# Writing out the loops over groups of units and over the last stage's batches on all engines

**Trace summary.** How to read it: one execution, slowest core, us unless ns; L and a number is a source line. 1 busy time by engine, 2 the same in 40 slices (tenths; PEclk the granted TensorE clock), 3 DMA queues, 4 the chain that set the end, 5 groups by cost and what they waited for, 6 DMA issues and landing times.

```text
span 1387.1 us, 39817 instructions
## 1 busy us (share of the span) xinstructions
PE 1228.3 (89%) x11184; PEld 1013.8 (73%) x11184; DVE 1222.8 (88%) x4922; ACT 1064.8 (77%) x3353; POOL 834.8 (60%) x889
## 2 busy tenths in 40 slices
PE   1599989898989899898989898989898999788897
PEld 1377878787878787777878787878787878666665
DVE  4899989898989999898989898989898988579996
ACT  4588878787878888787878686878787876568886
POOL 3677767676767677676767676767676754211110
PEclk9899999999999999999999999999999999989999
DMA  5201000002110000021100101111101000000000
GB/s 153 67 7 30 16 27 12 29 12 76 44 31 12 23 19 22 20 68 34 31 25 13 29 12 31 57 47 28 31 12 42 12 12 9 5 22 19 18 20 9
DMA packets 69117, 41.06 MB, mean 30 GB/s; under 512 B 14841, under 2 KB 63873, under 8 KB 68993
## 3 DMA queue, kind: packets, MB, share of 16 engines
q1 hardware_dynamic: 68992, 39.84, 10.1%
HBM read 23.29 MB, written 1.05 MB: 18 GB/s over the span
## 4 chain that ended last, share of the span: by engine, by line
issue 27%; DVE 24%; ACT 18%; PE 17%; POOL 3%; DVEq 1%; DMA 1%; ACTq 0%; SPq 0%; POOLq 0%
ACT prob L802 10%; DVE bias_acc L951 4%; PE M L582 3%; ACT relu_z L785 3%; PE O L552 3%; DVE score L998 3%; DVE qT L1123 3%; DVE hid L1073 3%; DVE st L1016 2%; PE M L628 2%; PE M L560 2%; PE L L689 1%; ACT probT L809 1%; ACT oT L814 1%; DVE rs L1025 1%
## 5 line engine op out<-in xcount | busy, mean ns | idle before, releaser
L802 ACT ACTIVATE prob<-score,nmax 128x128 f32<-128x128 f32 x1024 | 396.7, 390 | 182.7 <-DVE nmax L998 177.3
L1396 POOL TENSOR_TENSOR prob<-prob,rinv 128x512 f32<-128x512 f32 x256 | 293.9, 1148 | 234.0 <-DVE rinv L1006 231.9
L951 DVE SCALAR_TENSOR_TENSOR bias_acc<-relu_z,cst,bias_acc 128x512 f32<-128x512 f32 x370 | 339.7, 918 | 9.7 <-ACT relu_z L785 0.2
L785 ACT ACTIVATE relu_z<-dist_g,cst 128x512 f32<-128x512 f32 x386 | 294.9, 804 | 16.9 <-DMA cst<-cst_all 16.9
L998 DVE CUSTOM_DVE_ANT_0 score<-L,bias 128x128 f32<-128x128 f32 x1024 | 233.8, 282 | 4.2 <-PE L L528 1.5
L802 ACT ACTIVATION_READ_ACCUMULATOR prob<-score,nmax 128x1 f32 x1024 | 193.2, 189 | 0.0
L1391 POOL TENSOR_TENSOR sd<-mv,half 128x1 f32<-128x1 f32 x128 | 105.6, 825 | 120.4 <-DVE mv L1018 117.6
L538 PE MATMUL T<-ident,prob 128*128 128x128 f32 x1024 | 163.9, 284 | 4.7 <-POOL prob L1396 3.8
L552 PEld LDWEIGHTS O<-probT,v 128*64 128x64 f32 x2048 | 109.3, 136 | 62.0 <-issue 54.4
L582 PE MATMUL M<-wv,ctxT 128*128 128x512 f32 x256 | 147.0, 658 | 7.7 <-DVE hid L1073 5.1
L528 PE MATMUL L<-kT,qT 64*128 64x128 f32 x2048 | 149.6, 286 | 0.0
(11 more groups left out here) (134 smaller groups left out, 2226.7 us busy)
## 6 DMA issues: line engine op xcount, KB each, us to landing
dist_g<-in_fside_BxSxS SPq DMA_DIRECT2D x16, 256.0 KB, 2.7
mask_g<-in_mask_Bx1x1xS_ff SPq DMA_DIRECT2D x16, 256.0 KB, 3.5
ctxT<-ctxT_all SPq DMA_DIRECT2D x64, 64.0 KB, 1.9
xs<-x_all SPq DMA_DIRECT2D x64, 64.0 KB, 1.8
x_all<-xs SPq DMA_DIRECT2D x64, 64.0 KB, 1.9
wk<-in_L_xattn_Wk SPq DMA_DIRECT2D x4, 512.0 KB, 3.7
wv<-in_L_xattn_Wv SPq DMA_DIRECT2D x4, 512.0 KB, 4.3
wq<-in_L_xattn_Wq SPq DMA_DIRECT2D x4, 512.0 KB, 5.0
```

The costliest lines, as they stand in the source:

```text
L785: nc.scalar.activation(relu_z[:, z_slot(g, k), :], dist_g[:, :, :], ACT.Relu, bias=cst[:, C_BTH + k:C_BTH + k + 1], scale=cst[:, C_WTH + k ...
L802: last = nc.scalar.activation(prob[:, c, m, :], score[:, c, m, :], ACT.Exp, bias=nmax[:, c, m:m + 1], scale=-1.0, accum_out=rsum[:, c, m:m ...
L951: vec.scalar_tensor_tensor(out=bias_acc[:, :], in0=relu_z[:, z_slot(g, k), :], scalar=weight, in1=bias_acc[:, :], op0=ALU.mult, op1=ALU.ad ...
L1396: gp.tensor_tensor(prob[:, c, :, :], prob[:, c, :, :], rinv[:, c, :].rearrange("p (m o) -> p m o", o=1).broadcast_to([P, 4, P]), ALU.mult) ...
```

**Old kernel.**

| | us |
|---|---|
| median of 3 runs | 1383.88 (1382.38 to 1387.49) |
| the profiled execution, own time | 1388.81 |
| its span in the trace | 1387.1 |

**Task.**

```python
def _attention(x, src, dist, bias, Wq, Wk, Wv, Wo, Wth, bth, Wto, bto):
    q = jnp.einsum('bfd,dnh->bfnh', x, Wq) * H ** (-0.5)
    k = jnp.einsum('btd,dnh->btnh', src, Wk)
    v = jnp.einsum('btd,dnh->btnh', src, Wv)
    hbias = jax.nn.relu(dist[..., None] @ Wth + bth)
    qs_bias = (hbias @ Wto + bto)[..., 0]
    logits = jnp.einsum('btnh,bfnh->bnft', k, q)
    logits = logits + bias + qs_bias[:, None]
    w = jax.nn.softmax(logits, axis=-1)
    out = jnp.einsum('bnft,btnh->bfnh', w, v)
    return jnp.einsum('bfnh,nhd->bfd', out, Wo)
x = decoder_inputs
for i in range(L):                       # L = 4
    y = _attention(_norm(x), encoder_outputs, ...)
    x = x + y
    y = jax.nn.relu(_norm(x) @ Wf1[i] + bf1[i]) @ Wf2[i] + bf2[i]
    x = x + y
...
x = x + jnp.tanh(g_xattn[0]) * _L0_xattn_ref(_layernorm(x, axis=-1), ctx_1024, ...)
x = x + jnp.tanh(g_ffn[0]) * _L0_ffn_ref(_layernorm(x, axis=-1), ...)
```

**Modification.** Both hardware loops become Python loops, so that their bodies are emitted once per iteration, with constants where registers were: 14 groups of four steps and 2 groups of the last stage on every engine, and the middle groups of the first three layers on SyncE. Steps, operations, tiles and semaphores stay.

```diff
@@ walk
             for i in range(first, GROUP):
                 step(0, i)
-            with eng.Fori(1, groups - 1) as g:
+            for g in range(1, groups - 1):
                 for i in range(GROUP):
                     step(g, i)
@@ block.sync
                 else:
-                    with sp.Fori(1, GROUPS_PER_LAYER - 1) as gg:
+                    for gg in range(1, GROUPS_PER_LAYER - 1):
                         group(l, gg)
```

**Effect.** The edit saved 2.8% of the run time.

| | before | after |
|---|---|---|
| median | 1385.68 us (1382.38 to 1387.56, 4 runs) | 1347.70 us (1344.21 to 1348.06, 4 runs) |
| span of the profiled execution | 1387.1 us | 1346.0 us |

The ratio is 0.9723, with a 95% interval of 0.9695 to 0.975: 2.8% faster. The kernel before has a fourth run here, so its median is 1.8 us above the 1383.88 us that the prediction started from.

A forecast was written before the change was run, and what follows sets the result against it. VectorE was taken to set the pace, busy 65.56 of 72.00 us per group. 1383.9 - 47.6 (pauses) - 1 (last stage) + 4 (lost overlap or code fetching) = 1339.3, so 1339 us, range 1326 to 1357.

The forecast's parts named there:

- the steps inside a group: Inside the group loop: its steps are no longer than the straight ones of group 0, so nothing was counted.
- the last stages: Last stage's loop: one jump back, outputs 10.3 to 10.9 us apart without a pause of that size; 1 us gained.
- 13 pauses of VectorE at its own jump back: End of each group-loop iteration but the last: VectorE idles before rinv, 32.4 us together; the change removes this.
- The price of a pause: From bias to next group's first qT: 18.00 us behind a jump, 14.34 behind the entry; 13 x 3.66 = 47.6 us.
- a drained pipeline: After each jump back: other engines restart drained, so 47.6 us is lost rather than the bare 32.4 us idle.
- 4 us of reserve: Whole written-out kernel: 4 us set against the gain for lost overlap or fetching of the longer code.
- The rival: Straight code fetched from memory pauses VectorE 2.64 us in each of 56 written-out steps: 1484 us; chance of slower 0.05.

**Why the prediction was right, and which of its steps failed.**

The prediction was 1339 us, in 1326 to 1357. The kernel went from 1385.68 to 1347.70 us: the direction and the range held, and so did the cause that it named. Two terms of its sum did not, those for the steps inside a group and for the last stages, and its reason for one part of the price was wrong.

**Main cause: 13 pauses of VectorE at its own jump back.** The prediction said that VectorE stands still behind each jump back and that the other engines wait for it. This is shown. With VectorE alone in its loops, the other engines written out, 13 pauses of 31.1 us together came back and the kernel took 1375.3 us; with VectorE alone written out, the others in their loops, it took 1347.6 us, the whole gain. (The 1375.3 us are 8 us below the kernel before, mostly for a shorter step 1, told below.) With two groups in the body of VectorE's loop there were 6 jumps and 6 pauses, 14.6 us together.

**What the pause is.** The prediction left open why the jump costs. It is the code at the far top of the loop being brought in again, as these show together: a jump back over three instructions at the same place left no idle time over 0.53 us (1349.8 us); ScalarE, which jumps without a gap with one group in its body, paused 2.15 us at each of 6 jumps with two (1346.5 us, as others set the pace there); the instruction queue q14 carried 100 packets with VectorE in loops and 74 with VectorE written out, so the loop brought in its code over and over; and in each of the 13 pauses of the kernel before one packet of q14 starts 0.38 to 0.69 us after VectorE has stopped. The Trainium skill says under "Instruction fetch mechanics" of "Runtime: NRT & Kernel Launch" that a taken branch to code outside a window of two pages must fetch it before execution goes on; the traces agree, with pauses of 2.3 to 2.6 us for VectorE. How much code each engine keeps was not measured.

**The price of a pause: 47.6 us forecast, 49.6 us measured.** The prediction took 3.66 us for each jump, from the first loop iteration, which is entered without a jump back, against a later one, and the traces give 3.8. But it put the part above the idle time down to a drained pipeline. It is mostly TensorE's clock: TensorE idles 3.3 to 3.6 us while VectorE pauses, and the granted clock then falls from 2.4 to 1.2 GHz for a while, in all 13 groups of the kernel before. With VectorE alone in loops, step 0, the first of a group's four, took 16.60 us where the clock stayed at 1.00 over the next 14 us, 17.90 us at a mean of 0.88 and 19.21 us at 0.76, against 14.15 us without a pause.

**The step that failed: nothing was counted for the steps inside the group.** The prediction said that the loop's steps are no longer than straight ones and booked zero, with 4 us of reserve. They are in fact shorter, so writing them out costs: 0.47 us in step 2 and 0.43 in step 3, 12.6 us over 14 groups. The rows were there: between starts of qT, steps 2 and 3 of the straight group 0 take 16.99 and 18.36 us, those of the loop 16.51 and 17.92. Group 0 in the trace before, from qT to qT (start and end, length, then busy us and instructions of PE, PEld, DVE, ACT and POOL, granted clock, DMA share, GB/s):

```profile
87.35:104.34 16.99, 16.02 (x148) 13.33 (x146) 16.29 (x67) 14.14 (x47) 12.97 (x14) 1.00 0.05 13
104.34:122.70 18.36, 16.86 (x159) 13.94 (x156) 17.63 (x68) 14.62 (x48) 13.48 (x14) 1.00 0.11 32
```

A difference of 0.02 us goes ahead of this loss. In steps 2 and 3 GpSimd's sd, a 128x1 instruction whose result VectorE needs, starts 0.26 us after VectorE's mv, which gives it its input. VectorE's first bias term, bias_acc, starts 0.22 us after mv in loop code and 0.20 us in straight code. In the first case sd takes 0.55 us, in the second 1.10 us, and VectorE waits for it (5.8 us of such waits before, 14.0 after). With two idle waits put ahead of that term it started 0.30 us after mv, sd took 0.55 us in steps 1 to 3, and the written-out kernel went from about 1347.6 to 1329.3 us. So the start of bias_acc is shown to be what these steps hang on; that the two engines hold each other up is the likely reason. Step 1 shows the same from the other side: it is no shorter in the kernel before (17.01 us), where GpSimd's own loop starts sd at 0.34 us and sd takes 1.04 us, and it is 16.52 us with VectorE alone in loops, where sd starts at 0.26 us and takes 0.55. The Trainium skill says in "SBUF — State Buffer", "Who interferes with whom", that a VectorE instruction with two SBUF inputs contends with a GpSimd instruction that reads SBUF, and under "Summary: rules for kernel authors" that the second of them to issue is blocked fully until the first is done. At most half of that fits here: sd is longer where it starts 0.06 us or more behind bias_acc, but bias_acc takes 0.75 to 0.78 us beside the short sd and 0.75 us beside the long one, so VectorE is not held up by the length of sd.

**The last stages: 1 us forecast, 5.4 us measured.** From first to last output 1.8 us are gained; with VectorE alone in loops this stretch is 148.3 us, with it alone written out 147.1, so most of it goes with VectorE's loop there, its one jump and its code. The 3.0 us between the last bias and the first output go with TensorE's granted clock, whose mean over the stretch is 0.92 before (103.9 us) and 0.97 after (100.9 us). With VectorE alone written out it was 0.92 and the stretch took 104.0 us, with the two-group body 0.98 and 99.3 us. So this part follows where the clock happens to fall, and is no lasting gain of the change.

**The rival.** The strongest way to end slower was that straight code pauses as well because all of it must be brought in. More of it was brought in, as the instruction queues q8 and q14 moved 1.51 MB in place of 0.41 and 0.87 in place of 0.81, but VectorE did not pause: before rinv it has one wait of 0.3 us for "issue" over the whole span.

Sum of the forecast in its own terms: 47.6 + 1 - 4 = 44.6 us; in the profiled spans it was 41.1. The 12.6 us of longer steps and 3.1 us of later weights went past the reserve of 4 us, and in part luck made up for it: 3.0 us of the gain are the clock behind the last bias. The rest of the miss of 8.7 us is not in the terms: the profiled execution of the kernel before was 3.1 us above its median of 1385.68 us, and the forecast started 1.8 us below that median.

**What to carry to other kernels.**

Look for idle time with the releaser "issue" at the first line behind a loop's end, engine by engine: only an engine that sets the pace and has a long body has to be written out, which here was VectorE alone. Compare each step of the loop with the same step in straight code, not the pause alone: here bias_acc started 0.02 us earlier in straight code, and with the longer sd that took back a quarter of what the pauses had cost (12.6 of 49.6 us). Where such an order is at stake, try to delay the instruction that nobody waits for: two idle waits gave 18 us here.

**What the runs showed of the hardware that was not expected.**

- A jump back on VectorE costs 2.3 to 2.6 us idle with a body of four or eight steps, and nothing over 0.53 us with a body of one wait. ScalarE pays 2.15 us in the mean with eight steps in its body and nothing with four. One packet of the instruction queue q14 starts in each of the 38 pauses.
- A later start made a kernel faster: bias_acc 0.30 us after mv in place of 0.20 halves GpSimd's sd (1.10 to 0.55 us) and shortens each of three steps by 0.42 to 0.44 us. The length of sd goes with its start against bias_acc: 0.55 us up to 0.05 us behind it, 0.92 to 1.10 us from 0.06 us on.
- A pause of 2.4 us on VectorE became 3.3 us on TensorE, and what followed depended on the group: no fall of the granted clock, or one that added 1.3 or 2.6 us.
